# A scan block, an attention block and experts on one core: rows' products one step later, and 14 row maxima made at the end of the scan block

## The diff under test

The rows' products go from steps 16 and 17 to 17 and 18; the delta products of the first half, the softplus of the first half and the split follow (the split by two steps). The steps of the norm before layer 2 (`NORM_F`) move by one where its last batch is not concerned. Two of the four gate products of batch 0 go from its step 0 to step 15 of the batch before it. The first 14 of the first quad's 64 products and maxima are made at the end of the scan block, in the banks of `psB`: six before the last `add_du`, eight behind the last gate, and the results are copied to `mpiece` in the attention block. There the steps of the norms, q and k are set anew, and the v product is made in two halves. The lines left out only hand `early_max` on.

```diff
--- before.py
+++ after.py
@@ -39,6 +39,7 @@
 KX = P
 ONES = -1.0058441162109375
 STACKED = 16 * 2 * PAIRS
+EARLY_MAX = 14
 
 
 def load_stack_pair(sp, scratch, i, pair, stack_in):
@@ -102,6 +103,7 @@
         w_v = sb("w_v", [P, DIM])
 
         early = sb("early", [P, 2, NH2, L])
+        early_max = sb("early_max", [P, EARLY_MAX])
         stack_in = sem("stack_in")
         early_set = sem("early_set")
 
...
...
@@ -207,6 +209,8 @@
         bB_done = sem("a_bB_done")
         bC_done = sem("a_bC_done")
         cbc_ready = sem("a_cbc_ready")
+        max_filled = sem("a_max_filled")
+        max_emptied = sem("a_max_emptied")
         dA_ready = sem("a_dA_ready")
         dBu_ready = sem("a_dBu_ready")
         scans = sem("a_scans")
@@ -257,8 +261,8 @@
             8: (("gate", 0, 0), ("gate", 0, 1)),
             9: (("conv", 1, 0),), 10: (("conv", 1, 1),), 11: (("conv", 1, 2),), 12: (("conv", 1, 3),),
             13: (("gate", 1, 0), ("gate", 1, 1)),
-            16: (("rows", 0),), 17: (("rows", 1),),
-            19: (("delta", 0, 0),), 20: (("delta", 0, 1),),
+            17: (("rows", 0),), 18: (("rows", 1),),
+            20: (("delta", 0, 0),), 21: (("delta", 0, 1),),
             22: (("delta", 1, 0),), 23: (("delta", 1, 1),),
             25: (("rturn", 0),), 26: (("rturn", 1),),
             27: (("q", 0),), 28: (("q", 1),),
@@ -272,26 +276,28 @@
             26: (("k", 0),), 27: (("k", 1),),
             28: (("v", 0), ("v", 1)),
         }
+        GATES_0 = ((-1, 15), (0, 0))
         OF_BEFORE = ("out", "rturn", "q", "k", "v")
 
         def table(b):
 
             return LAST_PRODUCTS if b == B - 1 else PRODUCTS
 
-        TURN, ROWS, EARLY = 1, 17, 4
+        TURN, ROWS, EARLY = 1, 18, 4
         OUT, RTURN, KS = (4, 4), (26, 23), (30, 27)
         TAPPED = HB // 2
         FIRST = [psC[:, 0], psC[:, 1], psB[:, 0, 0:HB], psB[:, 0, HB:L]]
         STEPS, LAG = NH2 * NS, 2
-
-        SILU_AT, SOFT_AT = 14, (21, 24)
+        BEFORE_Y = 6
+
+        SILU_AT, SOFT_AT = 14, (22, 24)
         ADD_1, GATE_1, ADD_0, GATE_0 = 1, 2, 18, 21
-        SPLIT, DU_AT = (18, 19, 20), (25, 28)
+        SPLIT, DU_AT = (20, 21, 22), (25, 28)
 
 
         NORM_X = (3, 4, 6)
         NORM_Y = ((7, 8, 10), (7, 8, 10))
-        NORM_F = ((14, 15, 17), (13, 14, 16))
+        NORM_F = ((13, 15, 18), (13, 14, 16))
         NORM_R = ((20, 20, 23), (18, 18, 20))
         SUBTRACT = ({29: (0, 0), 30: (0, 1), 0: (1, 2), 1: (1, 3)}, {26: 0, 27: 1, 28: 2, 29: 3})
         MIDDLE = ({30: (0, 0), 31: (0, 1), 1: (1, 2), 2: (1, 3)}, {27: 0, 28: 1, 29: 2, 30: 3})
@@ -313,9 +319,9 @@
 
         def products(s, b, before, after):
 
-            if b == 0 and s == 0:
-                for at in itertools.product(range(NH2), range(NB)):
-                    yield "gate", 0, at
+            if (b, s) in GATES_0:
+                for c in range(NB):
+                    yield "gate", 0, (GATES_0.index((b, s)), c)
             for what, *at in table(b).get(s, ()):
                 of_before = what in OF_BEFORE
                 if before if of_before else after:
@@ -585,11 +591,35 @@
                             sum_states(j - LAG)
                         for product_s in products(step, b, b >= 1, b + 1 < B):
                             product(*product_s)
-                for j in range(B * STEPS - LAG, B * STEPS):
-                    sum_states(j)
+                qs, ks = early_stacks(early)
+
+                def maximum(n):
+
+                    h, q, c = n // (QT * NB), n // NB % QT, n % NB
+                    if n < 2 * NB:
+                        pe.wait_ge(scans, B * STEPS - 1 + n // NB)
+                    else:
+                        pe.wait_ge(max_emptied, n - 2 * NB + 1)
+                    nc.tensor.matmul(psB[:, n // NB % 2, half(n % NB)], qs[0:KM, h, q * P:(q + 1) * P], ks[0:KM, h, half(c)],
+                                     start=True, stop=True).then_inc(max_filled, 1)
+
+                pe.wait_ge(stack_in, STACKED)
+                for n in range(NB):
+                    maximum(n)
+                sum_states(B * STEPS - 2)
+                for n in range(NB, BEFORE_Y):
+                    maximum(n)
+                sum_states(B * STEPS - 1)
+                for n in range(BEFORE_Y, BEFORE_Y + 2 * NB):
+                    maximum(n)
+                n = BEFORE_Y + 2 * NB
                 for s in range(OUT[0] + 1):
                     for product_s in products(s, B, True, False):
                         product(*product_s)
+                        for n in range(n, n + NB):
+                            maximum(n)
+                        n += 1
+                assert n == EARLY_MAX
 
             @block.scalar
             def _(act):
@@ -877,11 +907,19 @@
                         nc.vector.tensor_tensor_scan(state[:, j % STATES, :], dA[:, j % SLOTS, :], psB[:, j % 2, :],
                                                      0.0, ALU.mult, ALU.add).then_inc(scans, 1)
                         behind_scan(step, b, b >= 1, b + 1 < B)
+                def maxima(lo, hi):
+
+                    for n in range(lo, hi):
+                        dve.wait_ge(max_filled, n + 1)
+                        nc.vector.reduce_max(early_max[:, n:n + 1], psB[:, n // NB % 2, half(n % NB)], AX).then_inc(max_emptied, 1)
+
+                maxima(0, BEFORE_Y)
                 add_du(B - 1, 1)
                 gate(B - 1, 1)
-
-
-def attention(nc, sem, io, xs, xf, ident, halfneg, ssum, ssum2, rstd, xn, ln1w, cen, sqr, w_q, w_k, w_v, attn, bc, early, stack_in, expert_load, expert_loads):
+                maxima(BEFORE_Y, EARLY_MAX)
+
+
+def attention(nc, sem, io, xs, xf, ident, halfneg, ssum, ssum2, rstd, xn, ln1w, cen, sqr, w_q, w_k, w_v, attn, bc, early, early_max, stack_in, expert_load, expert_loads):
 
 
 
@@ -937,9 +975,9 @@
         def emptied_before(job):
             return job - 2
 
-        SQUARES_AT = (7, 29, 40)
-        MEAN_AT = 21
-        TURN_AT, Q_AT, K_AT, V_AT = 52, 57, 63, 69
+        SQUARES_AT = (20, 37, 47)
+        MEAN_AT = 32
+        TURN_AT, Q_AT, K_AT, V_AT = 56, 61, 65, (70, 73)
 
         var_ready = sem("b_var_ready")
         rstd_ready = sem("b_rstd_ready")
@@ -966,6 +1004,7 @@
         slot_filled = sem("h_slot_filled")
         slot_emptied = sem("h_slot_emptied")
         mx_ready = sem("h_mx_ready")
+        kept = sem("h_kept")
         m_ready = sem("h_m_ready")
         shift_in = sem("h_shift_in")
         vq_ready = sem("h_vq_ready")
@@ -1120,11 +1159,11 @@
                         last = nc.tensor.matmul(psS[:, 1 - t, n * HB:(n + 1) * HB], (w_q, w_k)[t][:], rmsT[:, n, :], start=True, stop=True)
                     last.then_inc(qkv_done, 1)
 
-                def v_rows():
+                def v_rows(n):
 
                     pe.wait_ge(part1_ready, 2)
-                    for q in range(QT):
-                        last = nc.tensor.matmul(psS[:, 1, q * P:(q + 1) * P], rmsT[:, q // BLK, q % BLK * P:(q % BLK + 1) * P], w_v[:], start=True, stop=True)
+                    for q in range(n * BLK, (n + 1) * BLK):
+                        last = nc.tensor.matmul(psS[:, 1, q * P:(q + 1) * P], rmsT[:, n, (q - n * BLK) * P:(q - n * BLK + 1) * P], w_v[:], start=True, stop=True)
                     last.then_inc(qkv_done, 1)
 
                 jobs = 0
@@ -1213,7 +1252,7 @@
                             piece(ahead_i, first + 2 + pair)
 
                 pe.wait_ge(stack_in, STACKED)
-                for n in range(NMAX + LEAD * PACE):
+                for n in range(EARLY_MAX, NMAX + LEAD * PACE):
                     if n == NMAX:
                         maxima_out(0)
                         pe.wait_ge(stack_in, 2 * STACKED)
@@ -1223,8 +1262,8 @@
                         q_or_k(0)
                     if n == K_AT:
                         q_or_k(1)
-                    if n == V_AT:
-                        v_rows()
+                    if n in V_AT:
+                        v_rows(V_AT.index(n))
                     piece(n // NMAX, n % NMAX)
                 pe.wait_ge(const, CONST)
                 pe.wait_ge(shift_in, 48)
@@ -1252,7 +1291,7 @@
                     act.wait_ge(qkv_done, t + 1)
                     nc.scalar.activation(rest[t], psS[:, 1 - t, :], ACT.Copy).then_inc(part1_ready, 1)
                     nc.scalar.activation(part(t, 0), psS[:, 1 - t, :], ACT.Copy).then_inc(part1_ready, 1)
-                act.wait_ge(qkv_done, 3)
+                act.wait_ge(qkv_done, 2 + NB)
                 nc.scalar.activation(v_all[:, LASTB * QT:, :].rearrange("p q d -> p (q d)"), psS[:, 1, :], ACT.Copy).then_inc(v_kept, 1)
 
                 def middle_part(t):
@@ -1349,12 +1388,14 @@
                             row_maxima(ahead_i)
 
                 mean(1, fb)
-                for n in range(NMAX):
+                nc.vector.tensor_copy(mpiece[:, 0, 0:EARLY_MAX], early_max[:]).then_inc(kept, 1)
+                for n in range(EARLY_MAX, NMAX):
                     if n == MEAN_AT:
```

(7 more changed lines are left out.)

## What the kernel has to compute

```python
# layer 1: selective scan, 256 inner channels, 16 states
xx, res = split(layernorm(x) @ in_w.T)              # 256 + 256
xx = silu(causal_conv4(xx) + conv_b)
delta, B, C = split(xx @ xproj_w.T, [8, 24])        # 8 + 16 + 16 columns: "rows"
delta = softplus(delta @ dt_w.T + dt_b)
carry = exp(delta * A) * carry + delta * B * u      # along the 1024 tokens, for each of 16 states
y = sum over states of carry * C, + u * D
x1 = x + layernorm((y * silu(res)) @ out_w.T)
# layer 2: on layernorm(x1)
h = f + attention(rmsnorm(f) * ln1_w)               # 16 heads of 8, softmax over 1024 keys
h = h + moe(rmsnorm(h) * ln2_w)                     # 8 experts of 256, the two largest weighted
out = x1 + layernorm(h)
```

## Baseline

| | |
|---|---|
| median of 3 runs | 1835.78 us (1832.39 to 1837.68) |
| profiled execution | 1833.22 us, span 1831.4 us |
| granted TensorE clock, mean | 0.961 of full |
| PE (TensorE matmul) busy | 1674.2 us (91%) |
| DVE (VectorE) busy | 1420.0 us (78%) |
| ACT (ScalarE) busy | 1045.4 us (57%) |
| POOL (GpSimd) busy | 509.0 us (28%) |
| scans (VectorE, 128) | 292.5 us, 2285 ns each |
| row maxima (VectorE, 1024) | 640.2 us, 683 ns each |
| exponentials (ScalarE, 512) | 496.3 us, 1021 ns each |

### One profiled run, no edit

The page is one execution under the profiler, slowest core; times in us unless marked ns, Lnnn a source line. Parts: engine busy times, 40 slices in busy tenths (PEclk is TensorE's granted clock), DMA queues, the critical chain, the costliest instruction groups (busy, mean ns, idle before and its releaser), DMA issues. The chain is left out here.

```text
span 1831.4 us, 20720 instructions
## 1 busy us (share of the span) xinstructions
PE 1674.2 (91%) x7760; PEld 731.5 (40%) x7760; DVE 1420.0 (78%) x2052; ACT 1045.4 (57%) x1317; POOL 509.0 (28%) x290
## 2 busy tenths in 40 slices
PE   5888888998877779899999999999999799999997
PEld 3343443443333322233333333333332356666665
DVE  2779999888899688788888888888885146666655
ACT  3777678778655316566666666666667532222221
POOL 3556777967888652000000000000000000000000
PEclk9899999999999868899999999999999899999999
DMA  2000000100110223311111101111000000000000
GB/s 72 1 1 1 0 1 0 47 0 1 38 35 1 81 40 97 74 27 27 27 28 27 27 27 27 26 26 23 8 2 2 1 1 1 12 7 6 7 6 12
DMA packets 32364, 38.64 MB, mean 21 GB/s; under 512 B 7040, under 2 KB 19592, under 8 KB 32264
## 3 DMA queue, kind: packets, MB, share of 16 engines
q1 hardware_dynamic: 32264, 37.31, 9.0%
HBM read 26.94 MB, written 9.96 MB: 20 GB/s over the span
## 5 line engine op out<-in xcount | busy, mean ns | idle before, releaser
L1305 DVE TENSOR_REDUCE mpiece<-banks 128x1 f32<-128x512 f32 x1024 | 640.2, 683 | 96.2 <-PE banks L1143 93.2
L1271 ACT ACTIVATE probs<-psS 128x1024 f32<-128x1024 f32 x512 | 496.3, 1021 | 243.9 <-PE psS L1159 243.5
L460 POOL TENSOR_TENSOR state<-state,cbc 128x1024 f32<-128x1024 f32 x128 | 316.7, 2483 | 131.1 <-DVE state L877 112.5
L877 DVE TENSOR_TENSOR_SCAN state<-dA,psB 128x1024 f32<-128x1024 f32 x128 | 292.5, 2285 | 6.6 <-issue 2.9
L1169 PE MATMUL banks<-probs,vq 128*32 128x512 f32 x2048 | 274.5, 607 | 0.0
L1143 PE MATMUL banks<-k_stack,q_stack 96*128 96x512 bf16 x768 | 266.5, 387 | 4.3 <-DVE mpiece L1305 4.1
L567 PE MATMUL psY<-state,ident 128*128 128x512 f32 x512 | 254.6, 621 | 14.0 <-POOL state L460 9.9
L1159 PE MATMUL psS<-q_stack,k_stack 128*128 128x512 bf16 x768 | 228.8, 381 | 7.2 <-DMA q_stack<-m_parts 6.5
L1670 ACT ACTIVATE gate<-psA 128x512 f32<-128x512 f32 x128 | 76.3, 597 | 235.8 <-PE psU L1601 235.8
L1085 POOL COPY vq<-v_all 128x256 f32<-128x256 f32 x16 | 6.3, 400 | 647.3 <-PE banks L1169 647.3
L1743 DVE TENSOR_TENSOR hT<-gate,psU 128x512 f32<-128x512 f32 x128 | 87.6, 687 | 110.2 <-ACT gate L1670 109.6
(11 more groups left out here) (227 smaller groups left out, 1680.1 us busy)
## 6 DMA issues: line engine op xcount, KB each, us to landing
q_stack<-scratch SPq DMA_DIRECT2D x108, 64.0 KB
k_stack<-scratch SPq DMA_DIRECT2D x108, 64.0 KB
scratch<-parts SPq DMA_DIRECT2D x36, 128.0 KB
early<-scratch SPq DMA_DIRECT2D x72, 64.0 KB
out<-xs SPq DMA_DIRECT2D x8, 256.0 KB, 2.3
scratch_v<-conv_w SPq DMA_DIRECT2D x6, 256.0 KB, 2.0
v_all<-scratch_v SPq DMA_DIRECT2D x3, 512.0 KB, 4.1
scratch<-attn SPq DMA_DIRECT2D x4, 256.0 KB
```

Source lines behind the costliest of these rows:

```text
L460: nc.gpsimd.tensor_tensor(state[:, j % STATES, :], state[:, j % STATES, :], cbc[:, j % CSLOTS, :], ALU.mult).then_inc(hc_ready, 1)
L877: nc.vector.tensor_tensor_scan(state[:, j % STATES, :], dA[:, j % SLOTS, :], psB[:, j % 2, :], 0.0, ALU.mult, ALU.add).then_inc(scans, 1)
L1271: nc.scalar.activation(probs[:, u % 2, pair, :], psS[:, pair, :], ACT.Exp, scale=SCALE).then_inc(exp_done, 1)
L1305: nc.vector.reduce_max(mpiece[:, i % 2, n:n + 1], next_slot(), AX).then_inc(slot_emptied, 1)
```

## Measured

New time over old: 0.9899, so faster.

The changed kernel takes 1816.53 us, median of 4 runs (1815.97 to 1820.25), beside 1836.05 us before (1832.39 to 1837.68, 4 runs). The ratio is 0.9899, 95% interval 0.9884 to 0.9915: 15.6 to 21.3 us less. The profiled execution of the changed kernel is the longest of its four (1820.25 us), that of the kernel before (1833.22 us) is shorter than three of its four timed runs, so the two traces are only 13.0 us apart (spans of 1831.4 and 1818.4 us).

A forecast was written before the change was run, and what follows sets the result against it. VectorE was taken to set the pace from 56 to 612 us, its idle time counting, and its reductions up to the first scores. 1835.8 - 6 - 8 = 1821.8 us; predicted 1822 us, 8 in 10 between 1813 and 1831.

The forecast's parts named there:

- 6 in the scan block: Scan block: shorter VectorE waits and moved gates, less 4.5 us taken back at step 23, net about -6 us.
- 8 by the row maxima made early: End of scan block and opening of attention: 14 pieces moved and the v product halved, net about -8 us.
- 14 reductions less in the opening, 14 x 0.604 = 8.5 us: Block up to the first scores: VectorE's reductions set it, and 14 pieces less save 8.5 us.
- The scan block ends about 2 us later for the added pieces: Scan block's end: with eight pieces beside the out products, VectorE ends it about 2 us after ScalarE's former 623.68 us.
- The six pieces ahead of the last sum of states push it by 0.4 us: Ahead of add_du: six pieces (3.6 us) fit into VectorE's 4.56 us wait, pushing the last sum by 0.4 us.
- The v product made in two halves returns 1.5 of the 2.32 us that VectorE waited behind it: Attention block before the first scores: halving the v product should return 1.5 of the 2.32 us wait.
- VectorE's wait for the copy of the rows (6.4 us in three batches) goes, and its 5.39 us wait of batch 0 for the broadcast of step 18 shrinks by 2 us: Scan block: later rows' products should take nearly all of the 6.4 us and about 2 us of the 5.39 us wait.
- Two gate products moved ahead of the first step give 1.9 us: Batch 0: two of four gate products leave the place before the 3.76 us wait, 1.9 us less.
- ScalarE in step 23, waiting for the later split of B and C, takes back 4.5 us: Scan block: the split ends behind step 22, ScalarE's second delta copies wait, costing 1.5 us per batch, 4.5 us.
- The forecast's strongest way to the other side: ScalarE paces step 23, 3 to 5 us more per batch; about 1836 us; within 0.3% 0.09, slower 0.04.

## Afterwards

### Why the prediction came near, and which of its steps were off

The forecast was 14 us less: 6 in the scan block, 8 by the row maxima made early. Measured were 15.6 to 21.3 us less (1816.53 us), the right direction and within the range given, but more than the sum. The scan block was forecast too high and the maxima too low, so it is in part luck that the total came this near. With the maxima and the attention block's new steps alone the kernel took 1821.73 us beside 1834.2 us, ratio 0.9933 (0.9918 to 0.9948); with the scan block's tables alone 1829.84 us, ratio 0.998 (0.997 to 0.9989). **The main cause is therefore the shorter opening of attention**: from its first reduction to the first exponential 53.1 us instead of 64.8 us in the traces. Fourteen of its reductions of row maxima are made before it, six in a wait of VectorE and eight beside stores that end the scan block anyway. By the medians the two parts give 12.47 and 4.36 us, 16.8 us together; the changed kernel lies 17.7 us below the same 1834.2 us, and 19.5 us below the four runs of the kernel before that it was first compared with (1836.05 us). Most of what seems left over is thus the difference between two medians of the same kernel.

- *14 reductions less in the opening, 14 x 0.604 = 8.5 us.* Right, and the largest term. VectorE sets this stretch: it was busy for 59.6 of 64.8 us before and for 49.7 of 53.1 us after.
- *The scan block ends about 2 us later for the added pieces.* This step failed; it cost nothing. The last computation did end later, 15.3 us after the last scan's start instead of 14.0 us, but it does not end the block. The forecast read the block's end from it (623.68 us), while the next block began only at 626.79 us: stores of the parts of q and k were moving at about 92 GB/s until 625.9 us. With one of GpSimd's subtractions made before its last multiply, so that the stores did not pause at 615 us, and nothing else changed in the kernel before, the next block began 15.4 us after the last scan's start instead of 17.1 us. In every trace with the stores fed as before, with the added pieces or without, it was 17.0 or 17.1 us: the pieces lay under the stores.
- *The six pieces ahead of the last sum of states push it by 0.4 us.* They did not: VectorE's operation behind that sum began 6.85 us after the last scan's start in both traces.
- *The v product made in two halves returns 1.5 of the 2.32 us that VectorE waited behind it.* In one piece at full clock it makes VectorE wait 0.7 us; the 2.32 us of the trace before came with a product of 3.57 us at the low clock. The 11.7 us of the opening are 8.5 us of reductions, 1.9 us of waits (VectorE's waits there fell from 5.0 to 3.1 us in all), and 1.2 us that the forecast did not have: a bf16 copy of the remainder of the maxima took 0.86 instead of 2.10 us. In the trace before it began 0.1 us after a subtraction of GpSimd and ended with it, in the changed kernel's it began 1.3 us after one, and that ended sooner after it. The copy took 0.85 or 0.86 us in all five traces with attention's new steps, 2.10 or 2.11 us in the three without.
- *VectorE's wait for the copy of the rows (6.4 us in three batches) goes, and its 5.39 us wait of batch 0 for the broadcast of step 18 shrinks by 2 us.* Both happened: the first is gone from the waits, the second is 2.69 us. Part of it came back at once as waits for TensorE's broadcast behind the moved rows' products (1.72 us in batch 0). A wait of 3.4 us for ScalarE's squares, which the forecast did not have, went as well; it is gone in every trace with the new scan tables and there in every one with the old.
- *Two gate products moved ahead of the first step give 1.9 us.* Right: from the first scan to the third it took 8.5 to 8.8 us in the traces with them moved, and 10.2 to 10.8 us in those without.
- *ScalarE in step 23, waiting for the later split of B and C, takes back 4.5 us.* This step failed: a loss came, but by another mechanism, and that its size is of the same order is luck. No wait of VectorE for ScalarE appeared there. The loss is VectorE's bf16 copy of the split: 2.84 instead of 0.66 us in each of three batches, 6.5 us. The split moved to steps 20 to 22, its copy met the gate (VectorE's multiplication by silu(res)) of step 21, and came second; GpSimd's multiply had then begun (153.46 us, the copy at 154.35 us), and the copy ended 0.54 us after the multiply. With the gate moved to step 23 and nothing else changed, the copy was first in line: 0.66 us again, and from the third scan to the last it took 533.1 instead of 539.9 us, the kernel 1810.34 us (ratio 0.987 to before, 0.9855 to 0.9884).
- *The forecast's strongest way to the other side*, ScalarE as the pace of step 23 at 3 to 5 us a batch, did not occur.

On that copy the Trainium skill, "SBUF — State Buffer", section "Who interferes with whom", has the mechanism: a cast by VectorE can take a port pair that it shares with GpSimd, the pair is locked for a whole instruction, and whoever starts second is blocked. The traces agree on both sides: the copy that starts 0.89 us after the multiply takes 2.84 us, the one that starts 0.23 us before it takes 0.66 us, and the multiply is then 2.65 us long. The same section says that an operation of VectorE with two inputs in SBUF contends with one of GpSimd that reads SBUF. By that rule the gate delays the multiply, and the trace agrees: 3.19 us behind a gate started 0.23 us earlier, and 3.18 us behind a subtraction of 1.19 us with two such inputs started 0.23 us earlier and no copy beside it, against 2.35 us with neither.

A reading that fell on the way: the changed kernel's trace has its first scan 2.3 us later than before, which looked like the price of the gates moved ahead of it. With the gates back it was late as well (59.68 us). The stretch before the first scan differs by up to 3.4 us between traces in which its code is the same (55.76 to 59.17 us with the two gate products moved). Part of that is the granted clock under the delta products: their two groups took 3.15 and 3.61 us in the latest of these traces and 1.95 and 1.94 us in the earliest. Where the rest comes from was not settled.

### What to carry to other kernels

When a step table moves an operation of VectorE that converts or copies, look at what stands before it behind the same release: there it can fall behind GpSimd's next start and grow by most of what GpSimd's operation takes (by 2.18 us here, beside a multiply of 3.19 us), and this shows as busy time and in no list of waits. Read a block's end from what the next block's first instruction waited for, stores included; if a store ends it, computation added below it is free as long as it ends before the store does. And compare two traces by stretches within a stage, since a stretch such as the one before the first scan here differed by up to 3.4 us between executions of the same code.

### What the runs showed of the hardware that was not expected

A bf16 copy of 64 x 1024 takes 0.66 or 2.84 us by the order in which it and GpSimd's multiply of 128 x 1024 start, with 1.1 us between the two orders (0.23 us before, 0.89 us after). A bf16 copy of 32 x 128, started 0.1 us after a subtraction of GpSimd on 128 x 1024, took 2.10 us; with nothing beside it the same copy takes 0.21 us in the later quads. Stores of 128 KB from one queue moved at about 92 GB/s one behind the other, so the last six (0.8 MB) needed some 8.5 us. The next block began 0.8 to 0.9 us after the stores' last traffic in every trace, also where they ended 1.7 us sooner behind the last scan (14.5 us instead of 16.2 us).
